# Attention layer on eight cores: another order in the last steps, stores behind moves, buffers cleared earlier

## The chip, the cores and the metric

The kernel runs on the 8 cores of one Trainium2 chip. Each core computes its own eighth of the batch, and no core waits for another. The metric is the device time of the slowest core in microseconds (us). Engines are named as in the profile: PE is TensorE, DVE is VectorE, ACT is ScalarE, POOL is GpSimd, SP is the engine that only issues DMAs here.

## What is computed

```python
Q = jnp.einsum('bnd,hdk->bhnk', x, W_Q)      # x: 512 examples, 64 tokens, 128 features
K = jnp.einsum('bnd,hdk->bhnk', x, W_K)      # 8 heads of 32
V = jnp.einsum('bnd,hdk->bhnk', x, W_V)
scores = jnp.einsum('bhnk,bhmk->bhnm', Q, K) * SCALE
attn = jax.nn.softmax(scores, axis=-1)
ctx = jnp.einsum('bhnm,bhmk->bhnk', attn, V)
ctx = ctx.transpose(0, 2, 1, 3).reshape(x.shape[0], x.shape[1], H * ATT)
return jax.nn.relu(ctx + x @ W_res)
```

## The kernel before

A core has 64 examples, 4096 tokens. A tile is 128 tokens (two examples), a pair is two tiles, and there are 16 pairs, 0 to 15 (`LAST`). Steps 0 to 15 score one pair each, and step 16 is the rest. Every projection is three matmuls of rounded high and low parts (`three_products`), so x and the weights are split first, on DVE, ACT and POOL.

What happens to a pair q:

- PE projects keys and queries, from pair 2 on for two pairs at once (`project_group`), and ACT copies them out of PSUM (`kq_banks`).
- PE makes the scores in two halves of 64 small matmuls (`first_scores`, `second_scores`, line 360). The first half waits until pair q - 1 is off the score banks.
- DVE takes the `maxima`, subtracts them (`shift`, line 612) and transposes 32x32 blocks (`turn_blocks`).
- ACT takes the exponential (`exp`, line 524). For each two of the pairs 0 to 13, sixteen DMAs of 64 KB then move the blocks to where a whole transpose puts them (`move_blocks`, line 188), eight issued by SP and eight by POOL. Pairs 14 and 15 are transposed by PE instead (`transpose`, line 403), and ACT takes the exponential out of PSUM (`exp_turned_by_pe`).
- PE projects V and the residual in six matmuls of 512 columns (`project_vr`, line 304). ACT copies V into `v_blocks` in four pieces, between the ones that sum the probabilities, and the residual into `res_sb` (`copy_vr`, lines 511 and 515). For pair 15 the residual stays in PSUM.
- PE multiplies probabilities and V in 64 matmuls, 32 for pairs 14 and 15 (`attend`, line 426), five steps (`LAG`) after the scores. Contexts share one place, `ctx_banks`, so `attend(q)` waits until DVE has read pair q - 1; pair 13 goes to `kq_banks` and pair 15 to `score_banks`.
- DVE divides by the sums (`context`), POOL adds the residual (`add_residual`, line 269), ACT makes the relu (`finish`, line 539), SP stores (`store`, line 198). For pair 15 DVE adds and makes the relu itself, a tile at a time, and ACT issues the very last store (line 578).

Each engine runs its own list in the order in which the code stands. `CTX_PAIRS` says in which step the contexts of which pairs are made by DVE, POOL, ACT and SP; PE's places are written out in its `step`.

At the start PE runs matmuls on zeros (`keep_busy`, line 434) before its first data are there. POOL clears the four `v_blocks` (line 236) two at a time, sets their ones, and splits the V weights and later tiles of x.

Of the kernel before, what the change touches and what calls it, by code (L numbers as in the profile page):

```python
# [7 lines left out]
def build_attention_program(nc: bass.Bass, x_t: bass.AP, w_t: bass.AP, out: bass.AP):  # L8
# [33 lines left out]
    CTX_PAIRS = {q + LAG: [q] for q in range(PAIRS - 6)}  # L42
    CTX_PAIRS.update({LAST: [LAST - 5, LAST - 4], LAST + 1: [LAST - 3, LAST - 2, LAST - 1, LAST]})
# [4 lines left out]
    SP_BLOCKS, POOL_BLOCKS = range(8), range(8, QB * QB)  # L48
# [3 lines left out]
    with ctx:  # L52
# [139 lines left out]
        @block.sync  # L192
        def _(sp):
            def store(first, tiles, done, count):
                i, u = first // GT % O_RING, first % GT
                rows = out[first * TILE:(first + tiles) * TILE, :].rearrange("(t p) f -> p t f", p=TILE)
                sp.wait_ge(done, count)
                sp.dma_start(rows, out_sb[i][:, u:u + tiles, :]).then_inc(stored[i], 16)

            def step(s):  # L200
                if s % 2 == 0 and s - 1 in DMA_PAIRS:
                    sp.wait_ge(exped, s)
                    move_blocks(sp, (s - 1) // 2, SP_BLOCKS, moved)
                for q in CTX_PAIRS.get(s, []):
                    if q < LAST:
                        store(2 * q, 2, finished, q + 1)

            sp.dma_start(w_in[:, 0:F], w_t[:, 0:F]).then_inc(w_loaded[0], 16)
            sp.dma_start(w_in[:, F:2 * F], w_t[:, F:2 * F]).then_inc(w_loaded[1], 16)
            for i in range(1, len(X_LOADS)):  # L210
                a, b = X_LOADS[i]
                sp.dma_start(x_in[:, a:b], x_t[:, a:b]).then_inc(x_loaded[i], 16)
                if i == 2:
                    sp.dma_start(w_in[:, 2 * F:], w_t[:, 2 * F:]).then_inc(w_loaded[2], 16)
            for s in range(STEPS):
                step(s)
            store(TILES - 2, 1, last_finished, 1)

            groups = TILES // GT
            for i in range(O_RING):  # L220
                stores = 2 * len(range(i, groups, O_RING)) + (1 if (groups - 1) % O_RING == i else 0)
                sp.wait_ge(stored[i], 16 * stores)

        @block.gpsimd
        def _(pool):
# [57 lines left out]


            set_zeros(v_blocks[:2])
# [4 lines left out]
            set_zeros(v_blocks[2:])  # L290
# [5 lines left out]
        def _(pe):  # L296
# [139 lines left out]
            def step(s):  # L436
# [15 lines left out]
                elif s == LAST:  # L452
                    first_scores(s)
                    attend(LAST - 5)
                    project_vr(LAST)
                    attend(LAST - 4)
                    second_scores(s)
                    transpose(LAST - 1)
                else:
                    attend(LAST - 3)  # L460
                    transpose(LAST)
                    for q in (LAST - 2, LAST - 1, LAST):
                        attend(q)

            pe.wait_ge(zeros_set, 1)
            keep_busy(8)
# [8 lines left out]
        def _(act):  # L475
# [64 lines left out]

            def step(s):
                if s >= 2:
                    copy_vr(s - 2)
                if s == LAST:
# [3 lines left out]
                    copy_vr(LAST)  # L548
# [14 lines left out]
            round_x(0)  # L563
            copy_queries(0)
            round_x(1)
# [7 lines left out]
            finish(LAST - 5)  # L573
            exp_turned_by_pe(LAST)
            for q in (LAST - 4, LAST - 3, LAST - 2, LAST - 1):
                finish(q)
            act.wait_ge(last_finished, 2)
# [4 lines left out]
        def _(dve):  # L582
# [81 lines left out]
            def finish_last(u):  # L664
                o = out_sb[LAST // 2 % O_RING][:, 2 + u, :]
                dve.wait_ge(last_added, u + 1)
                nc.vector.tensor_scalar(o, o, 0.0, None, ALU.max).then_inc(last_finished, 1)

# [27 lines left out]
            for q in (LAST - 3, LAST - 2, LAST - 1):  # L696
                context(q)
            for u in range(2):
# [3 lines left out]
                finish_last(u)  # L702
# [26 lines left out]
```

## Time and profile before

| | us |
|---|---|
| three runs | 107.78, 108.17, 109.14 |
| median | 108.17 |
| the profiled execution | 108.67 |
| its spans, cores 0 to 7 | 106.9, 103.4, 102.9, 105.1, 104.6, 104.8, 104.7, 104.6 |
| core 0: PE busy | 95.0 (89%) |
| core 0: DVE busy | 80.1 (75%) |
| core 0: ACT busy | 75.7 (71%) |
| core 0: POOL busy | 65.0 (61%) |

A span runs from a core's first instruction to its last; the time of a run holds the slowest core's span and what lies around it. Busy shares are means over the whole span. A row's "idle before" is how long the engine stood still ahead of it, with the instruction that ended the wait; "issue" means that nothing the profile shows ended it. Rows such as "x64" stand for that many instructions one after the other.

### The profile page before, as it was taken

Reading aid. Unit: us, or ns where it says so; the run is one execution under the profiler, and the core shown is the slowest. Engines: PE = TensorE matmul, PEld = TensorE weight load, DVE = VectorE, ACT = ScalarE, POOL = GpSimd, SP = SyncE. Lnnn points to the kernel's source line nnn. Section 1 sums busy time; section 2 is a strip of 40 time slices with the busy share of each in tenths; the row PEclk is TensorE's granted clock in tenths of the full one; section 3 lists DMA queues with packets and bytes.
Section 4 is the critical chain, followed back from the end, with each engine's and each line's share of the span. In section 5 each row is a group of like instructions: output and inputs, shape, how many; then the busy total and the mean of one; then the engine's idle time right before and its main releaser. Section 6 shows DMA issues by size and latency. Waiting matters only on the chain.

```text
span 106.9 us, 4994 instructions; the slowest of 8 cores (102.9 to 106.9 us)
## 1 busy us (share of the span) xinstructions
PE 95.0 (89%) x2218; PEld 74.3 (70%) x2219; DVE 80.1 (75%) x103; ACT 75.7 (71%) x134; POOL 65.0 (61%) x106
## 2 busy tenths in 40 slices
PE   5998998999999999999999999999999999399600
PEld 2376875778778787878787878787878787288500
DVE  1532999998898989898989898979797923931860
ACT  4115476889889597979797979797979869926220
POOL 7003998498259769935993599419831974404710
PEclk9999999999999999999999999999999999985997
DMA  1789400047117404842483338342943294431453
GB/s 51 211 202 325 184 15 0 6 128 230 41 49 218 132 6 141 252 122 92 126 263 93 123 108 265 92 143 89 283 125 105 69 296 111 121 104 53 149 177 117
DMA packets 10021, 14.48 MB, mean 135 GB/s; under 512 B 2192, under 2 KB 6800, under 8 KB 9872
## 3 DMA queue, kind: packets, MB, share of 16 engines
q1 hardware_dynamic: 7920, 10.23, 30.1%
q0 software_dynamic: 1792, 3.67, 12.6%
q8 instruction: 17, 0.28, 1.2%
q10 hardware_dynamic: 288, 0.26, 0.7%
q14 instruction: 4, 0.03, 0.1%
HBM read 2.62 MB, written 4.19 MB: 64 GB/s over the span
## 4 chain that ended last, share of the span: by engine, by line
PE 76%; DVE 10%; ACT 6%; issue 4%
PE kq_banks L304 21%; PE score_banks L360 18%; PE vr_banks L304 17%; PE ctx_banks L426 12%; PE ctx_banks L434 4%; ACT v_blocks L511 4%; DVE shifted L612 2%; DVE row_max L603 2%; DVE x_hi L671 2%; PE kq_banks L426 2%; PE score_banks L403 1%; DVE turned L627 1%; ACT res_sb L515 1%; PE score_banks L426 1%; DVE context_sb L651 1%
## 5 line engine op out<-in xcount | busy, mean ns | idle before, releaser
L269 POOL TENSOR_TENSOR out_sb<-res_sb,context_sb 128x512 f32<-128x512 f32 x15 | 19.3, 1288 | 17.0 <-DVE context_sb L638 17.0
L188 POOL DMA_DIRECT2D probs_t<-probs x56 | 27.8, 503 | 2.4 <-ACT probs L524 2.4
L511 ACT ACTIVATE v_blocks<-vr_banks 64x256 f32<-64x256 f32 x60 | 23.0, 383 | 5.2 <-PE vr_banks L304 4.7
L603 DVE TENSOR_REDUCE row_max<-score_banks 128x16 f32<-128x1024 f32 x16 | 19.6, 1223 | 8.0 <-PE score_banks L360 8.0
L360 PE MATMUL score_banks<-kT,qT 32*64 32x64 f32 x1024 | 22.2, 223 | 2.1 <-DVE shifted L612 0.5
L360 PEld LDWEIGHTS score_banks<-kT,qT 32*64 32x64 f32 x1024 | 17.8, 132 | 7.5 <-PE score_banks L360 3.4
L252 POOL TENSOR_TENSOR x_lo<-x_in,x_hi 128x256 fp32r<-128x256 f32 x15 | 10.9, 733 | 16.3 <-DVE x_hi L671 9.3
L426 PEld LDWEIGHTS ctx_banks<-v_blocks,probs_t 128*32 128x32 f32 (+1 forms) x864 | 13.8, 111 | 6.4 <-issue 6.3
L426 PE MATMUL ctx_banks<-v_blocks,probs_t 128*32 128x66 f32 (+1 forms) x864 | 16.1, 223 | 2.0 <-issue 2.0
L627 DVE STREAM_TRANSPOSE turned<-shifted 128x1024 f32<-128x1024 f32 x14 | 17.4, 1245 | 0.5
L612 DVE TENSOR_TENSOR shifted<-score_banks,row_max 128x1024 f32<-128x1024 f32 x14 | 17.1, 1224 | 0.5
L524 ACT ACTIVATE probs<-turned 128x1024 f32<-128x1024 f32 x14 | 14.7, 1052 | 0.0
L304 PE MATMUL kq_banks<-x_hi,w_lo 128*128 128x512 f32 (+1 forms) x32 | 14.2, 445 | 0.0
L304 PE MATMUL kq_banks<-x_lo,w_hi 128*128 128x512 f32 (+1 forms) x32 | 12.6, 393 | 0.0
L304 PE MATMUL kq_banks<-x_hi,w_hi 128*128 128x512 f32 (+1 forms) x32 | 12.4, 387 | 0.0
L304 PE MATMUL vr_banks<-w_lo,x_hi 128*128 128x512 f32 x30 | 11.9, 397 | 0.0
L304 PE MATMUL vr_banks<-w_hi,x_lo 128*128 128x512 f32 x30 | 11.7, 390 | 0.0
L304 PE MATMUL vr_banks<-w_hi,x_hi 128*128 128x512 f32 x30 | 11.7, 389 | 0.0
L539 ACT ACTIVATE out_sb<-out_sb 128x512 f32<-128x512 f32 x15 | 9.2, 623 | 3.3 <-POOL out_sb L269 3.3
L638 DVE TENSOR_TENSOR context_sb<-ctx_banks,inv_sum 128x512 f32<-128x512 f32 x14 | 9.7, 691 | 0.5
L493 ACT ACTIVATE qT<-kq_banks 128x1024 f32<-128x1024 f32 x7 | 7.2, 1027 | 3.6 <-PE kq_banks L304 3.6
L489 ACT ACTIVATE kT<-kq_banks 128x1024 f32<-128x1024 f32 x7 | 7.2, 1026 | 3.1 <-PE kq_banks L304 3.1
(62 smaller groups left out, 105.5 us busy)
## 6 DMA issues: line engine op xcount, KB each, us to landing
out<-out_sb SPq DMA_DIRECT2D x15, 256.0 KB, 2.5
probs_t<-probs SPq DMA_DIRECT2D x56, 64.0 KB, 2.8
probs_t<-probs POOLq DMA_DIRECT2D x56, 64.0 KB
x_in<-x_t SPq DMA_DIRECT2D x1, 1024.0 KB, 12.0
x_in<-x_t SPq DMA_DIRECT2D x1, 512.0 KB, 8.6
w_in<-w_t SPq DMA_DIRECT2D x2, 128.0 KB, 3.1
x_in<-x_t SPq DMA_DIRECT2D x1, 256.0 KB, 7.7
w_in<-w_t SPq DMA_DIRECT2D x1, 256.0 KB, 7.8
```

Source lines behind the costliest of these rows:

```text
L188: eng.dma_start(probs_t[g % P_RING][to:to + BLOCK, n, :, :, :].rearrange("p u hp k -> p (u hp k)"), probs[g % 2][BLOCK * n:BLOCK * n + BLO ...
L252: nc.gpsimd.tensor_tensor(x_lo[:, c], x_in[:, c], x_hi[:, c].bitcast(fp32), ALU.subtract).then_inc(x_split, 1)
L269: nc.gpsimd.tensor_tensor(out_sb[i][:, u, :], res_sb[q % R_RING][:, :, :], context_sb[q % C_RING][:, :, :], ALU.add).then_inc(added, 1)
L304: last = nc.tensor.matmul(psum, stationary, moving, start=(n == 0), stop=(n == 2))
L360: last = nc.tensor.matmul(score[j][N * b:N * b + N, u, 2 * c + i, :], qT[q // 2 % 2][rows, c, tok], kT[q // 2 % 2][rows, c, tok], start=Tr ...
L426: last = nc.tensor.matmul(ctx_of(q)[to, u].rearrange("p (j hp) e -> p j hp e", j=2)[:, :, hp, :], stationary, v_blocks[q % V_RING][:, u, n ...
L511: last = nc.scalar.activation(v_blocks[q % V_RING][64 * j:64 * j + 64, :, b, :, j, 0:ATT], v[:, :, j, :, :], ACT.Copy)
L524: nc.scalar.activation(probs[q // 2 % 2][:, :, u, :].rearrange("p c u k -> p c (u k)"), turned[q % 2][:, :, :], ACT.Exp, scale=SCALE).then ...
L603: nc.vector.tensor_reduce(out=row_max[q % 2][:, :], in_=score_banks[:, :].rearrange("p (h k) -> p h k", k=N), axis=AX.X, op=ALU.max).then_ ...
L612: last = nc.vector.tensor_tensor(shifted[q % 2][:, :].rearrange("p (kh h k) -> p h kh k", kh=2, h=2 * H), score_banks[:, :].rearrange("p ( ...
L627: nc.vector.transpose(turned[q % 2][:, :, :].rearrange("p c q -> p (c q)"), shifted[q % 2][:, :]).then_inc(turns_made, 1)
L638: nc.vector.tensor_tensor(context_sb[q % C_RING][:, :, :].rearrange("p u (h k) -> p u h k", h=H), ctx_of(q)[:, :, :, 0:ATT], inv_sum[q % 2 ...
```

## The change

At the start, POOL clears buffers 2 and 3 of V behind the second split of the weights instead of behind the V weights, and sets the ones of all four last. PE runs ten matmuls on zeros instead of eight, and ACT rounds pair 1 of x ahead of the first queries' copy.

In every second step, SP's stores stand behind the moves of that step, and SP issues seven moves and POOL nine. In the last steps, the context of pair 11 goes behind the shift of pair 15 on DVE, POOL and SP, PE's order changes, and the two relus of pair 15 go from DVE to ACT.

```diff
-    CTX_PAIRS = {q + LAG: [q] for q in range(PAIRS - 6)}
-    CTX_PAIRS.update({LAST: [LAST - 5, LAST - 4], LAST + 1: [LAST - 3, LAST - 2, LAST - 1, LAST]})
+    CTX_PAIRS = {q + LAG: [q] for q in range(PAIRS - LAG)}
+    CTX_PAIRS[LAST + 1] = list(range(PAIRS - LAG, PAIRS))
...
-    SP_BLOCKS, POOL_BLOCKS = range(8), range(8, QB * QB)
+    SP_BLOCKS, POOL_BLOCKS = range(7), range(7, QB * QB)
...
                 if s % 2 == 0 and s - 1 in DMA_PAIRS:
                     sp.wait_ge(exped, s)
                     move_blocks(sp, (s - 1) // 2, SP_BLOCKS, moved)
-                for q in CTX_PAIRS.get(s, []):
-                    if q < LAST:
-                        store(2 * q, 2, finished, q + 1)
+                for q in CTX_PAIRS.get(s - 1, []):
+                    store(2 * q, 2, finished, q + 1)
...
             set_zeros(v_blocks[:2])
+
+            pool.wait_ge(w_split, 2)
+            set_zeros(v_blocks[2:])
             rest_x(1)
             rest_x(2)
             rest_x(3)
             split_vr_weights()
-            set_zeros(v_blocks[2:])
             set_ones()
...
                     first_scores(s)
                     attend(LAST - 5)
+                    second_scores(s)
+                    attend(LAST - 4)
+                    transpose(LAST - 1)
                     project_vr(LAST)
-                    attend(LAST - 4)
-                    second_scores(s)
-                    transpose(LAST - 1)
                 else:
                     attend(LAST - 3)
+                    attend(LAST - 2)
                     transpose(LAST)
-                    for q in (LAST - 2, LAST - 1, LAST):
-                        attend(q)
+                    attend(LAST - 1)
+                    attend(LAST)
...
-            keep_busy(8)
+            keep_busy(10)
...
+            def finish_last(u):
+                o = out_sb[LAST // 2 % O_RING][:, 2 + u, :]
+                act.wait_ge(last_added, u + 1)
+                nc.scalar.activation(o, o, ACT.Relu).then_inc(last_finished, 1)
...
-                    copy_vr(LAST)
...
             round_x(0)
+            round_x(1)
             copy_queries(0)
-            round_x(1)
...
             finish(LAST - 5)
+            copy_vr(LAST)
             exp_turned_by_pe(LAST)
             for q in (LAST - 4, LAST - 3, LAST - 2, LAST - 1):
                 finish(q)
+            for u in range(2):
+                finish_last(u)
...
-            def finish_last(u):
-                o = out_sb[LAST // 2 % O_RING][:, 2 + u, :]
-                dve.wait_ge(last_added, u + 1)
-                nc.vector.tensor_scalar(o, o, 0.0, None, ALU.max).then_inc(last_finished, 1)
...
-                finish_last(u)
```

PE's order in steps 15 and 16 before, from the first half of the scores of pair 15 to the attention of pair 13 (`vr_banks` rows are V products of pair 15, `probs_t2` is pairs 10 and 11, `probs_t0` 12 and 13, `probs_t1` 14 and 15, `identity` rows are transposes):

```order
L360 MATMUL score_banks<-kT1,qT1 64x64 x16
L426 MATMUL ctx_banks<-v_blocks2,probs_t2 32x2x33 x32
L304 MATMUL vr_banks<-w_lo,x_hi 128x512
L304 MATMUL vr_banks<-w_hi,x_lo 128x512
L304 MATMUL vr_banks<-w_hi,x_hi 128x512
...
L426 MATMUL ctx_banks<-v_blocks3,probs_t2 32x2x33 x32
L360 MATMUL score_banks<-kT1,qT1 64x64 x16
L403 MATMUL kq_banks<-identity,shifted0 128x128 x8
L426 MATMUL ctx_banks<-v_blocks0,probs_t0 32x2x33 x32
L403 MATMUL score_banks<-identity,shifted1 128x128 x8
L426 MATMUL kq_banks<-v_blocks1,probs_t0 32x2x33 x32
```

The same stretch in the changed kernel, to the attention of pair 14:

```order
L363 MATMUL score_banks<-kT1,qT1 64x64 x16
L429 MATMUL ctx_banks<-v_blocks2,probs_t2 32x2x33 x32
L363 MATMUL score_banks<-kT1,qT1 64x64 x16
L429 MATMUL ctx_banks<-v_blocks3,probs_t2 32x2x33 x32
L406 MATMUL kq_banks<-identity,shifted0 128x128 x8
L307 MATMUL vr_banks<-w_lo,x_hi 128x512
L307 MATMUL vr_banks<-w_hi,x_lo 128x512
L307 MATMUL vr_banks<-w_hi,x_hi 128x512
...
L429 MATMUL ctx_banks<-v_blocks0,probs_t0 32x2x33 x32
L429 MATMUL kq_banks<-v_blocks1,probs_t0 32x2x33 x32
L406 MATMUL score_banks<-identity,shifted1 128x128 x8
L429 MATMUL ctx_banks<-v_blocks2,probs_t1 64x2x33 x16
```

The six V products stand behind the transposes of pair 14, the scores' second half ahead of the attention of pair 11, and the attention of pair 13 ahead of the transposes of pair 15.

SP's list before, from the moves of pairs 10 and 11 on (`probs_t` rows are moves, `out` rows are stores of pairs 7, 8, 9, 10 and 11, and so on):

```order
L188 DMA probs_t2<-probs1 32x512 x8
L198 DMA out<-out_sb0 128x2x256
L198 DMA out<-out_sb1 128x2x256
L188 DMA probs_t0<-probs0 32x512 x8
L198 DMA out<-out_sb1 128x2x256
L198 DMA out<-out_sb2 128x2x256 x2
L198 DMA out<-out_sb0 128x2x256 x2
```

The same in the changed kernel:

```order
L188 DMA probs_t2<-probs1 32x512 x7
L198 DMA out<-out_sb0 128x2x256 x2
L188 DMA probs_t0<-probs0 32x512 x7
L198 DMA out<-out_sb1 128x2x256 x2
L198 DMA out<-out_sb2 128x2x256 x2
L198 DMA out<-out_sb0 128x2x256 x2
```

The store of pair 8 stood between the two groups of moves, with a wait for its relu; now the last moves come ahead of it.

ACT's list before, from the copy of pair 14's V on (`kq_banks` and `vr_banks` are V of pairs 14 and 15, `probs_t1` exponentials, `out_sb` relus):

```order
L511 ACTIVATE v_blocks2<-kq_banks 64x2x4x32 x4
L515 ACTIVATE res_sb4<-kq_banks 128x512
L539 ACTIVATE out_sb1<-out_sb1 128x512
L511 ACTIVATE v_blocks3<-vr_banks 64x2x4x32 x4
L530 ACTIVATE probs_t1<-kq_banks 128x512 x2
L539 ACTIVATE out_sb2<-out_sb2 128x512
L530 ACTIVATE probs_t1<-score_banks 128x512 x2
L539 ACTIVATE out_sb2<-out_sb2 128x512
L539 ACTIVATE out_sb0<-out_sb0 128x512 x2
L539 ACTIVATE out_sb1<-out_sb1 128x512
L578 DMA out<-out_sb1 128x256
```

The same in the changed kernel:

```order
L515 ACTIVATE v_blocks2<-kq_banks 64x2x4x32 x4
L519 ACTIVATE res_sb4<-kq_banks 128x512
L543 ACTIVATE out_sb1<-out_sb1 128x512
L534 ACTIVATE probs_t1<-kq_banks 128x512 x2
L543 ACTIVATE out_sb2<-out_sb2 128x512
L515 ACTIVATE v_blocks3<-vr_banks 64x2x4x32 x4
L534 ACTIVATE probs_t1<-score_banks 128x512 x2
L543 ACTIVATE out_sb2<-out_sb2 128x512
L543 ACTIVATE out_sb0<-out_sb0 128x512 x2
L543 ACTIVATE out_sb1<-out_sb1 128x512
L548 ACTIVATE out_sb1<-out_sb1 128x256 x2
L589 DMA out<-out_sb1 128x256
```

The copy of pair 15's V (`v_blocks3`) moved behind the exponentials of pair 14 and the relu of pair 10, and two relus of half size stand ahead of the last store.

## Rows read from the trace of the kernel before

**Rows 1.** The cores: span in us, mean granted TensorE clock

```profile
core 0: 106.9 us, clock 0.977
...
core 3: 105.1 us, clock 0.986
```

**Rows 2.** Stretches, core 0: us, busy (x instructions) by engine, PEclk, DMA share, GB/s

```profile
23.50:81.50 58.00, 57.06 (x1456) 45.50 (x1460) 51.19 (x62) 49.62 (x87) 39.62 (x63) 1.00 0.48 144
93.70:98.40 4.70, 4.64 (x138) 4.08 (x140) 0.95 (x2) 2.23 (x4) 1.28 (x1) 0.66 0.19 62
```

**Rows 3.** Timeline, core 0, start: start, us, engine line operation [idle before, releaser]

```profile
1.27 3.60 PE L434 MATMUL ctx_banks<-zeros 128*128 128x512 bf16 x8 [1.27 <-DVE zeros L689]
...
7.55 0.61 PE L434 MATMUL ctx_banks<-zeros 128*128 128x512 bf16 x2
...
13.62 2.29 DVE L671 CAST x_hi<-x_in 128x256 fp32r<-128x256 f32 x2
13.71 2.05 POOL L236 MEMSET v_blocks<- 128x1056 f32 x2
...
18.44 1.47 PE L360 MATMUL score_banks<-kT,qT 32*64 32x64 f32 x64 [0.53 <-DVE shifted L612]
```

**Rows 4.** Timeline of core 3, the scores of pair 2

```profile
19.14 1.46 PE L360 MATMUL score_banks<-kT,qT 32*64 32x64 f32 x64 [0.49 <-DVE shifted L612]
```

**Rows 5.** Timeline of core 0, around the last moves (SPq, POOL: issuing)

```profile
82.41 1.05 ACT L524 ACTIVATE probs<-turned 128x1024 f32<-128x1024 f32 x1
...
83.75 3.93 POOL L188 DMA_DIRECT2D probs_t<-probs  x8
...
84.00 0.38 SPq L198 DMA_DIRECT2D out<-out_sb  x1
...
84.42 5.77 SPq L188 DMA_DIRECT2D probs_t<-probs  x8
```

**Rows 6.** Timeline of core 0, the tail

```profile
86.28 1.14 PE L426 MATMUL ctx_banks<-v_blocks,probs_t 128*32 128x66 f32 x64
...
87.53 1.57 ACT L511 ACTIVATE v_blocks<-kq_banks 64x256 f32<-64x256 f32 x4 [0.94 <-issue]
...
89.11 0.60 ACT L515 ACTIVATE res_sb<-kq_banks 128x512 f32<-128x512 f32 x1
...
93.75 1.14 PE L426 MATMUL ctx_banks<-v_blocks,probs_t 128*32 128x66 f32 x64 [2.05 <-issue]
...
103.58 0.35 ACTq L578 DMA_DIRECT2D out<-out_sb  x1
```

**Rows 7.** DMA queues, core 0, 90.9 to 92.5: packets, MB, share of 16 engines

```profile
q8 instruction: 1, 0.02, 6.2%
```

**Rows 8.** Timeline of core 1, the tail

```profile
86.24 1.58 ACT L511 ACTIVATE v_blocks<-kq_banks 64x256 f32<-64x256 f32 x4 [0.95 <-issue]
...
93.29 1.57 PE L426 MATMUL kq_banks<-v_blocks,probs_t 128*32 128x66 f32 x64
...
95.78 1.11 PE L426 MATMUL score_banks<-v_blocks,probs_t 128*64 128x66 f32 x32
95.97 2.49 POOL L269 TENSOR_TENSOR out_sb<-res_sb,context_sb 128x512 f32<-128x512 f32 x2 [1.44 <-DVE context_sb L638]
...
96.29 0.69 DVE L638 TENSOR_TENSOR context_sb<-ctx_banks,inv_sum 128x512 f32<-128x512 f32 x1
...
98.49 0.63 ACT L539 ACTIVATE out_sb<-out_sb 128x512 f32<-128x512 f32 x1 [0.59 <-POOL out_sb L269]
...
100.00 0.35 ACTq L578 DMA_DIRECT2D out<-out_sb  x1
```

**Rows 9.** Casts of x, core 0: ns min/median/max, first and last start

```profile
L671 DVE CAST x_hi<-x_in x12: 250/252/1227, 13.6 to 64.9; 128x256 fp32r<-128x256 f32 x12
```

**Rows 10.** Chain that ended last, core 0: start, us, what

```profile
21.49 1.36 PE vr_banks L304 x6
```

**Rows 11.** Timeline of core 7, in attention 13

```profile
95.25 0.78 PE L426 MATMUL kq_banks<-v_blocks,probs_t 128*32 128x66 f32 x38 [0.94 <-issue]
```

More of the change, by code:

```diff
@@ L216, in _ @@
                 step(s)
+            for q in CTX_PAIRS[LAST + 1]:
+                if q < LAST:
+                    store(2 * q, 2, finished, q + 1)
             store(TILES - 2, 1, last_finished, 1)
@@ L695, in _ @@
                 step(s)
-            for q in (LAST - 3, LAST - 2, LAST - 1):
+            for q in range(LAST - 4, LAST):
                 context(q)
```

## The prediction

> **What bounds the kernel now.** I read the spans of the cores first. Core 0 ends last at 106.9 us and core 3 next at 105.1 [rows 1]; the run's time of 108.67 is core 0's span and 1.8 around it. This execution is 0.5 above the median of 108.17, so my sum starts from 108.67 and its result is set against 108.17. "Pair q" below is a pair of 128-token tiles, 15 the last.
>
> The table of windows comes second. From 23.5 to 81.5 TensorE is busy 57.06 of 58.00 us [rows 2]: nothing that the change does to DMA, DVE or ACT there can shorten it, and it issues the same matmuls. So the time can only move at the start, in the last steps (from 84), and after the last matmul.
>
> The timeline of core 0's start comes third. DVE's two casts of x (`round_x`) take 2.29 while POOL clears two V buffers for 2.05 beside them; the maxima of pair 1 and its shift are late, and TensorE waits 0.53 for the shift before the scores of pair 2 [rows 3]. Core 3 waits 0.49 in the same place [rows 4].
>
> The tail comes fourth. The moves of pairs 12 and 13 (probabilities turned by DMA) need `exp(13)`, which ends at 82.41 + 1.05 = 83.46. POOL starts its eight at 83.75, but SP first issues the store of pair 8 at 84.00, which waited for a relu that ACT does after `exp(13)`; SP's eight moves start at 84.42 and are issued until 90.19 [rows 5]. The attention of pair 12 on core 0 then starts at 93.75 after 2.05 us in which TensorE stands still [rows 6]. The wait is listed under "issue", and of the semaphores that this matmul waits for only the moves can be that late. In 90.9 to 92.5 one packet of the instruction queue keeps one of the 16 DMA engines busy for the whole window (6.2% of 16 engines) [rows 7], just when the last moves should land; I read it as the thing that held them up. After the wait the granted clock falls: 93.7 to 98.4 averages 0.66 of full speed, so half speed for two thirds of it [rows 2]. Core 1, 1.29 ahead by the copy of pair 14 on ACT (86.24 against 87.53), has neither the wait nor the slow stretch and issues its last store at 100.00, which is 101.29 on core 0's clock; core 0 does so at 103.58 [rows 6, 8]. The disturbance therefore costs 2.3 us.
>
> **The change part by part, on core 0.**
>
> *Start.* V buffers 2 and 3 are cleared behind the second split of the weights, in time where POOL waits for x anyway. A cast takes 0.25 in the median of all twelve [rows 9], so two fall from 2.29 to 0.5, the shift stops being late and the 0.53 goes [rows 3]. What is late next is TensorE itself. Setting the ones now falls beside the casts; even if it blocked them fully, the maxima must wait for the scores of pair 1 anyway, so 0. The swap of two roundings on ACT is hidden while ACT waits for the first queries: 0. Two more fillers cost 3.60 / 8 = 0.45 each at that stage [rows 3]: between 0 (TensorE would have waited for weights) and 0.9. The two fillers at 7.55 take 0.61, 0.3 each: what is pushed behind by 0.9 runs in part at that faster pace, so I take 0.35. Start: -0.53 + 0.35 = about -0.15, with bounds -0.5 and +0.4.
>
> *Moves.* SP starts them 0.9 earlier (83.5 instead of 84.42), because the store now stands behind them, and issues seven instead of eight at 5.77 / 8 = 0.72 each: done at 88.55 instead of 90.19. POOL issues nine at 3.93 / 8 = 0.49: done 0.5 later, at 88.2 [rows 5]. The last issue is 1.6 earlier in all. Queued behind the moves now: the store of pair 8, whose buffer nobody needs before pair 14. On POOL, the additions wait for DVE by then. Cost 0.
>
> *TensorE's order in the last steps.* The six V products of pair 15 go from between the attentions of pairs 10 and 11 to behind the transposes of pair 14. I lay the new order out with durations of the rows. Attention 10 starts at 86.28 [rows 6] and runs some 1.1; the second half of the scores takes 0.7, but attention 11 needs pair 10's context off its bank, which DVE has about 1.2 after TensorE goes on (96.29 + 0.69 against 95.78) [rows 8]: 88.55. So 0.45 us of TensorE stands bare where the V products covered it. Attention 11 to 89.65. The transposes of pair 14 need ACT's copy, done at 89.11 + 0.60 [rows 6]: 89.75 to 90.8. V products 1.36 [rows 10]: 92.15. Attention 12 has its moves by then even if it starts as long after SP's last issue as now (93.75 - 90.19 = 3.56 [rows 5, 6]): 88.55 + 3.56 = 92.1. So the wait of 2.05 is gone and its cover is the V products. Attentions 12 and 13 to 94.35, transposes of pair 15 to 95.4 (their shift is long done), attention 14 to 96.4, where attention 15 starts. Core 1's row, moved by 1.29, has it at 97.07. Undisturbed, the order thus wins 0.7.
>
> *A wait that the order does not show.* On core 7, attention 13 stops in the middle for 0.94 under "issue", with no semaphore in it [rows 11]; on core 1 the same attention takes 1.57 instead of the 1.14 of a whole attention on core 0 [rows 6, 8]. Such a stop fits instructions that have not arrived. The new order reaches that spot about 1.3 earlier. If the instructions arrive when they did, attention 15 cannot start before 98.0 (core 1's attention 13 goes on at about 94.15, that is 95.45, then half an attention, transposes, attention 14); if they come as much earlier, at 96.4. No row decides; I take the middle, 97.2, less the start's 0.15: 97.05. The Trainium skill, "Runtime: NRT & Kernel Launch", Instruction fetch mechanics, says the sequencer fetches the next block while it executes the current one, so that crossing a boundary is mostly hidden; by that, 96.25 would hold. Core 7's 0.94 speaks against it.
>
> *Relus of pair 15 on ACT.* They leave DVE, each half as large as ACT's relu of 0.63 [rows 8], but ACT must first do the relu of pair 14. Counted from the start of attention 15: context of 14 at 1.20, POOL's addition 2.49 / 2 = 1.25 with gaps to 2.55, relu 0.63 to 3.25, two half relus to 4.1 (each between half of 0.63 and all of it; I take 0.41, near the half). Core 1 needs 100.00 - 95.78 = 4.22 now [rows 8]. So this wins 0.1; with whole relus it loses 0.3.
>
> *Sum.* Core 0's last store at 97.05 + 4.1 = 101.15 instead of 103.58 [rows 6]: -2.4, span 104.5. Core 3 (105.1) wins its 0.49 at the start, its fillers lying in a wait for x, and 0.1 at the end: 104.5. The slowest is then 104.5, with 1.8 around it **106.3 us**: 2.2% under the profiled execution, 1.7% under the median. The bounds of attention 15 (96.25 to 98.0) alone make 105.5 to 107.2.
>
> **Rivals.** *Instructions arrive in time.* Attention 15 at 96.25, core 0 at 103.7, core 3 as much: 105.5. For it: in the middle of the kernel TensorE has no such wait. Against: [rows 8, 11]. The skill's page just named would give this one.
>
> *Instructions arrive when they did.* 98.0, so 105.4 of span: 107.2. For it: the wait is in cores 1 and 7 already. Against: an earlier boundary may ask for the next block earlier.
>
> *The moves are late all the same.* The instruction packet [rows 7] or nine moves of POOL hold them beyond 92.15 by about two, so attention 12 waits as now and starts at 94.15. Then the instructions have arrived, attention 15 starts at 98.25 with the start's 0.15 off, 1.2 later than mine: 107.5. Against: 1.6 earlier in issue.
>
> *Slower: the granted clock falls.* Place: attentions 11 to 13. The bare 0.45 and a stop for instructions add up to a wait like core 0's 2.05, after which the clock went to half. Price: two thirds of 4.7 at half speed, 1.6 [rows 2], and the wait, 1.3 more than mine: 106.3 + 2.9 = 109.2. It decides from a wait of about 2; core 7's 0.94 did not bring it. Against: it needs one stop twice as long as the longest seen.
>
> **How the numbers follow.** Forecast (106.3) 0.42; instructions in time (105.5) 0.18; instructions as before (107.2) 0.20; moves late (107.5) 0.12; clock falls (109.2) 0.08. The range leaves out the last and the lower edge of the first rival: 105.0 to 108.2. Over 2% faster means under 106.0, about what a measurement of this kernel can tell from no change: all but a little of the first rival and half of the forecast, 0.37. Over 2% slower is above 110.3: part of the last, 0.04. The rest, 0.59, is within 2%. The kernel before varied from 107.78 to 109.14, which is why the forecast's edge cannot be called.
>
> **What would show it.** Right: on every core the casts of x take about 0.25 each and no wait of TensorE for the shift stands before the scores of pair 2; the first score starts 0.1 to 0.4 later; SP's last moves start within 0.2 of `exp(13)`'s end; attention 12 starts right behind the V products with no wait; transposes of pair 15 wait for nothing; the granted clock stays full to the last matmul; ACT's last three relus stand back to back. Wrong: a wait of TensorE over 1 us in attentions 11 to 13 (the second rival), before attention 12 (the third), or a granted clock under 1 between 90 and 97 (the fourth); a slowest core whose start is late by over 1 us would also put the time outside, and nothing here would have foreseen it.

## The result, and the profile after

| | before | changed |
|---|---|---|
| median, us | 107.92 (9 runs) | 108.69 (9 runs) |
| lowest to highest, us | 107.02 to 109.14 | 108.35 to 108.96 |
| ratio, 95% interval | | 1.0088, 1.0064 to 1.0112 |
| beside each other on another chip, us | 107.11 | 108.42, ratio 1.0126, 1.0094 to 1.0158 |

The change makes the kernel about 1% slower. Forecast was 106.3 in a range up to 108.2. The profiled execution takes 108.96. Ratios leave out slow runs, such as those over 1.5% above the fastest of the same kernel: the profiled execution of the kernel before (108.67) is one, and so are seven of the twelve runs of `mixed_shift61`.

The cores of the changed kernel (span in us, mean granted clock), against [rows 1]:

```profile
core 0: 106.4 us, clock 0.982
...
core 4: 107.1 us, clock 0.980
```

Core 0 gained only 0.5, and core 4, at 104.6 before, is now the slowest. The start, in the timeline of core 0, against [rows 3]:

```profile
1.27 4.45 PE L437 MATMUL ctx_banks<-zeros 128*128 128x512 bf16 x10 [1.27 <-DVE zeros L695]
...
14.13 0.55 DVE L677 CAST x_hi<-x_in 128x256 fp32r<-128x256 f32 x2
...
18.23 1.48 PE L363 MATMUL score_banks<-kT,qT 32*64 32x64 f32 x64
```

On core 0 the wait for the shift is gone and two casts take 0.55; no core waits for the shift there now. All twelve casts (ns min/median/max), against [rows 9]:

```profile
L677 DVE CAST x_hi<-x_in x12: 249/252/380, 14.1 to 64.7; 128x256 fp32r<-128x256 f32 x12
```

The last moves on core 0, against [rows 5]:

```profile
82.22 1.05 ACT L528 ACTIVATE probs<-turned 128x1024 f32<-128x1024 f32 x1
...
83.29 5.89 SPq L188 DMA_DIRECT2D probs_t<-probs  x7
...
83.56 4.42 POOL L188 DMA_DIRECT2D probs_t<-probs  x9
```

SP starts 0.02 behind the end of `exp(13)` at 83.27 and is done at 89.18. The tail of TensorE on core 0, against [rows 6]: attention 10, attention 11 in two pieces, attention 12, attention 13 in two pieces, attention 15, and ACT's last store.

```profile
86.08 1.14 PE L429 MATMUL ctx_banks<-v_blocks,probs_t 128*32 128x66 f32 x64
...
88.42 0.90 PE L429 MATMUL ctx_banks<-v_blocks,probs_t 128*32 128x66 f32 x48 [0.57 <-DVE context_sb L649]
...
90.06 0.44 PE L429 MATMUL ctx_banks<-v_blocks,probs_t 128*32 128x66 f32 x16 [0.74 <-issue]
...
92.84 1.14 PE L429 MATMUL ctx_banks<-v_blocks,probs_t 128*32 128x66 f32 x64
...
93.79 0.65 PE L429 MATMUL kq_banks<-v_blocks,probs_t 128*32 128x66 f32 x32
...
95.43 0.67 PE L429 MATMUL kq_banks<-v_blocks,probs_t 128*32 128x66 f32 x32 [0.99 <-issue]
...
98.04 1.11 PE L429 MATMUL score_banks<-v_blocks,probs_t 128*64 128x66 f32 x32
...
101.95 0.35 ACTq L589 DMA_DIRECT2D out<-out_sb  x1
```

Attention 12 has no wait. But attention 11 starts behind a wait of 0.57 for the context on DVE, and stops after 48 of its 64 matmuls for 0.74 under "issue"; attention 13 stops after 32 for 0.99. Seven of the eight cores have both stops. On core 4 the second is the longest:

```profile
93.60 0.65 PE L429 MATMUL kq_banks<-v_blocks,probs_t 128*32 128x66 f32 x32
...
96.03 0.67 PE L429 MATMUL kq_banks<-v_blocks,probs_t 128*32 128x66 f32 x32 [1.79 <-issue]
```

Core 7 has only the first, of 1.33, and its transposes of pair 14 then run at half speed (timeline, and a stretch as [rows 2]):

```profile
89.50 0.67 PE L429 MATMUL ctx_banks<-v_blocks,probs_t 128*32 128x66 f32 x16 [1.33 <-issue]
90.10 1.97 PE L406 MATMUL kq_banks<-identity,shifted 128*128 128x128 f32 x8
```

```profile
90.10:92.70 2.60, 2.60 (x13) 2.43 (x11) 0.95 (x2) 1.19 (x3) 1.27 (x1) 0.50 0.24 75
```

Ahead of the stop of attention 13 on core 0 (94.44 to 95.43), the DMA queues carry a packet of instructions between 92.6 and 94.1 (packets, MB, share of 16 engines), against [rows 7]:

```profile
q8 instruction: 1, 0.02, 5.5%
```

That is 5.5% of 16 times 1.5 us, or 1.3 us for one packet. It ends at 93.98, and the next matmul comes 1.45 later, at 95.43. On core 4 the packet runs from 93.08 to 94.71, and the next matmul comes at 96.03. So it is with all fifteen stops of this execution: the matmuls go on 1.1 to 1.5 us behind the end of such a packet. Last, the stores of core 0 (timeline):

```profile
91.63 1.29 POOL L271 TENSOR_TENSOR out_sb<-res_sb,context_sb 128x512 f32<-128x512 f32 x1 [1.94 <-DVE context_sb L649]
...
96.72 1.09 ACT L534 ACTIVATE probs_t<-score_banks 128x512 f32<-128x512 f32 x2 [2.21 <-PE score_banks L406]
...
97.69 1.67 ACT L543 ACTIVATE out_sb<-out_sb 128x512 f32<-128x512 f32 x3
...
98.35 3.87 SPq L198 DMA_DIRECT2D out<-out_sb  x5
```

POOL has the sum of pair 11 ready at 92.92, but its relu stands on ACT behind the exponentials of pair 15, so the relus of pairs 11, 12 and 13 come together at 97.69 and SP issues five stores from 98.35 on. ACT issues the last store at 101.95, and the span ends 4.45 later; before, it was 3.3 later (103.58 to 106.9).

### The profile page after: what moved, and what is told of

Read it like the earlier page. It is cut to its first block, busy times and chain, and to the rows that moved or that the text cites. A ratio compares the mean times of both kernels' runs of the same rounds, so it can differ in the third digit from the quotient of the medians.

```text
span 107.1 us, 4999 instructions; the slowest of 8 cores (105.4 to 107.1 us)
## 1 busy us (share of the span) xinstructions
PE 93.9 (88%) x2220; PEld 73.4 (69%) x2221; DVE 77.6 (72%) x101; ACT 76.1 (71%) x136; POOL 68.7 (64%) x113
## 4 chain that ended last, share of the span: by engine, by line
PE 86%; issue 3%; DVE 2%; ACT 2%; POOLq 1%
PE kq_banks L307 24%; PE vr_banks L307 21%; PE score_banks L363 20%; PE ctx_banks L429 14%; PE ctx_banks L437 5%; DVE context_sb L649 1%; POOLq L52 1%; PE kq_banks L429 1%; PE score_banks L406 1%; PE kq_banks L406 1%; ACT out_sb L543 1%; ACT out_sb L548 1%; ACT qT L486 1%; DVE inv_sum L643 1%; DVE zeros L695 0%
## 5 line engine op out<-in xcount | busy, mean ns | idle before, releaser
L188 POOL DMA_DIRECT2D probs_t<-probs x63 | 31.3, 504 | 3.2 <-ACT probs L528 3.2
```

Source lines behind the costliest of these rows:

```text
L188: eng.dma_start(probs_t[g % P_RING][to:to + BLOCK, n, :, :, :].rearrange("p u hp k -> p (u hp k)"), probs[g % 2][BLOCK * n:BLOCK * n + BLO ...
```

## The experiments

Three theories. **Theory 1, stores bunch**: the late relus make a heap of stores that outlasts the last matmul. **Theory 2, instructions**: TensorE stops at fixed counts of instructions, and the new order puts too few long matmuls ahead of those counts. **Theory 3, the start**: the two more matmuls on zeros cost what the cleared buffers win. Ratios are to the kernel before on the same chip, where its median was 106.95 to 107.11; a median of an experiment is set against that. Stops are given as the idle time in the rows; some expectations count them about 0.2 longer.

### Does the order cost, or something else?

`old_tail`: the changed kernel with the order of the last steps undone.

```diff
-                    second_scores(s)
-                    attend(LAST - 4)
-                    transpose(LAST - 1)
                     project_vr(LAST)
+                    attend(LAST - 4)
+                    second_scores(s)
+                    transpose(LAST - 1)
...
                     attend(LAST - 3)
-                    attend(LAST - 2)
                     transpose(LAST)
-                    attend(LAST - 1)
-                    attend(LAST)
+                    for q in (LAST - 2, LAST - 1, LAST):
+                        attend(q)
```

(and `CTX_PAIRS`, the contexts behind the loop and `copy_vr(LAST)` as before).

> The changed kernel with the order of the last steps undone on all engines (V products of pair 15, second scores, transposes, the context of pair 11, the copy of pair 15's V), and the moves, stores, start and relus as changed. If the new order of the last steps is what costs (on the seven cores without the long wait the stretch from the scores of pair 2 to the last matmul went from about 79.7 to 80.8 us), the time falls by about 1, to 107.6 or under. If the order wins 0.7 undisturbed, as the forecast had it, and the loss is elsewhere (the start, the moves), the time rises to about 109.4.

Measured: 106.36, ratio 0.9935 (0.9905 to 0.9965), the lowest ratio of all runs, under both kernels. `order_only` is the reverse, that order alone put into the kernel before:

> The kernel before with the new order of the last steps alone (V products of pair 15, second scores, attention 13 ahead of the transposes of pair 15, the context of pair 11 and the copy of pair 15's V later), with start, moves, stores and relus as before. If the order is what costs, and the other parts together win what the run without the order showed (0.9935), ratio 1.009 / 0.9935 = 1.015 or, as the other parts alone gave 1.001, 0.998 and 0.999, 1.010 to 1.012. If the order costs only together with another part (moves, stores behind them), ratio 1.00.

Measured: 108.96, ratio 1.0176 (1.0133 to 1.0219). So the new order costs 1.85 us by itself, and the rest of the change takes 0.5 to 0.7 of it back (108.96 less 108.42 of the changed kernel on that chip; 0.65% of 107). TensorE on core 0 of `old_tail`: attention 11, the transposes of pair 15, attentions 13 and 15.

```profile
88.23 1.14 PE L429 MATMUL ctx_banks<-v_blocks,probs_t 128*32 128x66 f32 x64
...
92.86 1.09 PE L406 MATMUL score_banks<-identity,shifted 128*128 128x128 f32 x8 [0.79 <-DVE shifted L628]
...
93.89 1.14 PE L429 MATMUL kq_banks<-v_blocks,probs_t 128*32 128x66 f32 x64
...
95.94 1.11 PE L429 MATMUL score_banks<-v_blocks,probs_t 128*64 128x66 f32 x32
```

No attention stops, on any core. The one wait left is that for the shift of pair 15, 0.79 here and 0.50 to 0.79 on all cores (its second scores come late in this order). On core 4 of `order_only` attention 13 stops longest of all, and a stretch (as [rows 2]) shows what follows:

```profile
93.10 0.74 PE L426 MATMUL kq_banks<-v_blocks,probs_t 128*32 128x66 f32 x34
...
96.22 0.80 PE L426 MATMUL kq_banks<-v_blocks,probs_t 128*32 128x66 f32 x30 [2.38 <-issue]
```

```profile
96.20:101.40 5.20, 5.18 (x102) 4.60 (x101) 1.73 (x4) 2.75 (x5) 1.27 (x1) 0.67 0.09 28
```

After 2.38 us without a matmul the granted clock is 0.67 in the mean, so half speed for two thirds of 5.2 us. That is the fourth rival's mechanism. In the profile of the changed kernel it came on core 7, behind its stop of 1.33; core 0's clock stayed full to the last matmul.

### What makes TensorE stop?

`turn_between`: the transposes of pair 15 go back between attentions 12 and 13.

```diff
                     attend(LAST - 3)
-                    attend(LAST - 2)
                     transpose(LAST)
+                    attend(LAST - 2)
```

> The changed kernel with the transposes of pair 15 between the attentions of pairs 12 and 13, as before the change, and all else as changed. Theory 2, instructions: eight transposes (1.0 us) then run while the next block of instructions is fetched, the stop in attention 13 falls from 1.0 to 1.8 to under 0.6, the last matmul comes about 1.0 earlier, the exponentials of pair 15 and with them the heap of stores too: time about 107.6. If the stop has another cause, it stays as long, and the time stays at 108.7 or, by the earlier exponentials alone, falls by under 0.5.

Measured: 107.22, ratio 1.001 (0.9984 to 1.0037). On core 0 (end of attention 11, transposes of pair 15, attentions 13 and 15):

```profile
88.86 0.44 PE L429 MATMUL ctx_banks<-v_blocks,probs_t 128*32 128x66 f32 x16 [0.72 <-issue]
...
92.71 1.10 PE L406 MATMUL score_banks<-identity,shifted 128*128 128x128 f32 x8
...
93.74 1.30 PE L429 MATMUL kq_banks<-v_blocks,probs_t 128*32 128x66 f32 x64
...
95.95 1.11 PE L429 MATMUL score_banks<-v_blocks,probs_t 128*64 128x66 f32 x32
```

Attention 13 runs in 1.30 where it was 2.31 with its stop (95.43 + 0.67 - 93.79). The stop in attention 11, ahead of the edit, stays at 0.72. In attention 13 a stop is left on two of eight cores, 0.46 on core 4 and 0.21 on core 3. `shift61` leaves the order and adds instructions at the start:

```diff
-            keep_busy(10)
+            keep_busy(7)
+            for _ in range(64):
+                nc.tensor.matmul(ctx_banks[0:32, 0:32], zeros[:, 0:32], zeros[:, 0:32], start=True, stop=True)
```

> The changed kernel with the ten matmuls on zeros at the start made into seven and 64 tiny ones of 32 columns (about the same time), so that every later instruction of TensorE stands 61 matmuls further on in its list. Theory 2, instructions: the two stops of TensorE, 0.5 to 0.8 us in attention 11 and 1.0 to 1.8 in the middle of attention 13, sit at fixed counts of instructions; both leave these places, the V products and transposes then cover the fetch, the last attention starts 1.5 to 2 us earlier, and the time falls to about 107.0. A rival, a semaphore or a unit that these two attentions wait for: the stops stay at the same matmuls of attentions 11 and 13, and the time stays at 108.7.

Measured: 107.98, ratio 1.0064 (1.003 to 1.0099). Core 3, attentions 11, 13 and 14:

```profile
88.86 1.14 PE L429 MATMUL ctx_banks<-v_blocks,probs_t 128*32 128x66 f32 x64 [0.57 <-DVE context_sb L651]
...
93.39 1.11 PE L429 MATMUL kq_banks<-v_blocks,probs_t 128*32 128x66 f32 x64
...
95.45 1.03 PE L429 MATMUL ctx_banks<-v_blocks,probs_t 128*64 128x66 f32 x27
...
96.95 0.39 PE L429 MATMUL ctx_banks<-v_blocks,probs_t 128*64 128x66 f32 x5 [0.46 <-issue]
```

Both stops left their places on all eight cores, and on four of them one came in attention 14 (0.32 to 0.98). Neither a semaphore nor a buffer of attentions 11 and 13 can do that: the stops go by count. The time fell less than the expected 107.0: core 1, the slowest in this profile, stopped for 1.22 in the second scores as well.

The count can be read from `relus_only` (below), which has the old order: the second scores of pair 15 and attention 13 on core 5.

```profile
89.00 0.45 PE L360 MATMUL score_banks<-kT,qT 32*64 32x64 f32 x12
...
89.73 0.56 PE L360 MATMUL score_banks<-kT,qT 32*64 32x64 f32 x20 [0.29 <-issue]
...
93.89 0.65 PE L426 MATMUL kq_banks<-v_blocks,probs_t 128*32 128x66 f32 x26
...
95.23 0.78 PE L426 MATMUL kq_banks<-v_blocks,probs_t 128*32 128x66 f32 x38 [0.68 <-issue]
```

From the stop after 12 of the second scores' 32 matmuls to that after 26 of attention 13: 20 scores, 8 transposes, 64 of attention 12, 8 transposes and 26 make 126. In the changed kernel, from the stop in attention 11 to that in attention 13: 16 + 8 + 6 + 64 + 32 = 126 again. (A half of the scores is 32 rows of the trace; the description of the kernel before has 64, which is both halves.)

What ends a stop is a packet of instructions. In the profiles of the two kernels (the changed one twice), of the five experiments with another order or count and of `relus_only`, 82 stops stand in the middle of scores and attentions of the tail. Each ends 0.9 to 1.6 us behind such a packet, whether it lasted 0.2 or 2.4 us.

`mixed` is a third order, with long matmuls ahead of both places:

```diff
                     second_scores(s)
+                    project_vr(LAST)
                     attend(LAST - 4)
                     transpose(LAST - 1)
-                    project_vr(LAST)
...
                     attend(LAST - 3)
-                    attend(LAST - 2)
                     transpose(LAST)
+                    attend(LAST - 2)
```

> The changed kernel with a third order on TensorE: scores' first half, attention 10, scores' second half, V products of pair 15, attention 11, transposes of pair 14, attention 12, transposes of pair 15, attentions 13 to 15. Theory 2, instructions: large matmuls stand behind both places where the next block of instructions is asked for, so neither attention 11 nor 13 stops, and the V products cover the 0.57 for which attention 11 waits for DVE's context; against the run with the transposes between (ratio 1.001) TensorE's last matmul comes about 1.0 earlier, so the ratio to the kernel before is about 0.992. If the stops come from the attentions' own semaphores or buffers, they stay, and the ratio is 1.000 to 1.004.

Measured: 106.89, ratio 0.9993 (0.9971 to 1.0015). The expected 0.992 was missed. Attention 11's wait for the context is down to 0.15 to 0.18 and the stop in attention 11 is gone; over its runs the mean core takes 104.13 us, as in `old_tail` (104.15). But on four of eight cores attention 13 still stops for 0.78 to 1.06, here on core 5:

```profile
92.38 0.56 PE L429 MATMUL kq_banks<-v_blocks,probs_t 128*32 128x66 f32 x24
...
94.00 0.79 PE L429 MATMUL kq_banks<-v_blocks,probs_t 128*32 128x66 f32 x40 [1.06 <-issue]
```

The slowest core takes 105.12 in the mean of the runs, against 104.69 of `old_tail`; in the profiled execution it is core 1, with a stop of 0.78. `mixed_shift61` adds the 61 matmuls to it:

> The third order (V products between the scores' second half and attention 11, transposes of pair 15 between attentions 12 and 13; ratio 0.9993, with a stop of 1.0 to 1.3 us in attention 13 on four of eight cores) with seven large and 64 tiny matmuls on zeros instead of ten large ones at the start, 61 further on in TensorE's list. Theory 2, instructions: the block of 128 matmuls that ended in attention 13 now runs from the scores' second half over V products and transposes, so the stop leaves attention 13 on all cores and the slowest core gains up to 1: ratio 0.991 to 0.994, as good as or better than the run with the old order (0.9935). If stops come at other places instead (in attention 14, as the first shifted run had on three cores, 0.5 to 1.2), 0.997 to 1.000.

Measured: ratio 1.008 (1.0033 to 1.0127), median of all twelve runs 109.10. In the profiled execution (109.66) the stop left attention 13 on all cores and came in the second scores of pair 15, on three cores by 1.22 to 1.49. Core 4:

```profile
88.03 0.56 PE L363 MATMUL score_banks<-kT,qT 32*64 32x64 f32 x20
...
90.05 0.45 PE L363 MATMUL score_banks<-kT,qT 32*64 32x64 f32 x12 [1.46 <-issue]
```

This expectation missed: here the shift moved the stops and did not remove them.

### What do the stores cost?

`relu11_early`, the changed kernel with one relu moved:

```diff
+            finish(LAST - 4)
             exp_turned_by_pe(LAST)
-            for q in (LAST - 4, LAST - 3, LAST - 2, LAST - 1):
+            for q in (LAST - 3, LAST - 2, LAST - 1):
                 finish(q)
```

> The changed kernel with one edit on ACT: the relu of pair 11 (whose sum POOL has ready near 92.9 us) stands ahead of the exponentials of pair 15 instead of behind them. Theory 1, stores bunch: in the changed kernel the stores of pairs 11 to 15 (1152 KB) all start behind the exponentials of pair 15, near 98.3, and drain at some 205 KB a us; one store of 256 KB less in that heap ends the drain up to 1.2 us earlier, and the time falls by 0.7 to 1.2, to about 107.7. Theory 2, instructions alone: the end comes from TensorE's last matmul, which this edit does not move, so the time stays at 108.7 (within 0.2).

Measured: 107.76, ratio 1.0056 (1.0034 to 1.0078), about as theory 1 had it; but it ran on another chip than the changed kernel, whose interval (1.0064 to 1.0112) it overlaps. `no_mid_stores` takes three stores away and leaves those rows of the output out:

```diff
-            for q in CTX_PAIRS[LAST + 1]:
-                if q < LAST:
-                    store(2 * q, 2, finished, q + 1)
+            store(2 * (LAST - 1), 2, finished, LAST)
```

> The changed kernel without the stores of pairs 11, 12 and 13 (768 of the 1152 KB that go out last; these rows of the output are left out). Theory 1, stores bunch: from TensorE's last matmul to the last landing the changed kernel takes 6.1 us in the mean of its cores, of which 3.0 go to the issue of the last store; without the heap that store lands 2.0 behind its issue, so the stretch falls to about 5.0 and the ratio from 1.009 to about 0.999. If the heap costs nothing, the ratio stays at 1.009. Either way it is a floor for what another order of the stores can bring.

Measured: ratio 1.0082 (1.005 to 1.0113), on another chip than the changed kernel's 1.0088, so it decided nothing. Both were run again side by side:

> The changed kernel itself, on the chip on which the next three run, since the runs so far stood on other chips. If the chips are alike for it, ratio 1.009. If this chip shows it at about 1.015 (its cores' spans in its profile were 0.7 us longer in the mean than those of the run without the middle stores), the heap of stores is worth 0.6%.

> The changed kernel without the stores of pairs 11, 12 and 13 (these rows of the output are left out), beside the changed kernel on one chip. Theory 1, stores bunch: 0.5 to 1.0 us under the changed kernel, the mean core by as much. If the heap costs nothing, the same within 0.2 us.

Measured: 108.42 with the stores, 107.90 without (ratios 1.0126 and 1.0079). The heap costs 0.5 us. The last steps of core 0 to about SP's last landing, with the stores and without (stretches, as [rows 2]):

```profile
98.20:104.50 6.30, 0.49 (x18) 0.35 (x13) 2.52 (x7) 1.95 (x5) 1.26 (x1) 0.82 0.98 205
```

```profile
98.00:102.84 4.84, 0.46 (x16) 0.32 (x12) 2.48 (x7) 1.92 (x5) 1.26 (x1) 0.82 0.26 90
```

With them the DMA engines are busy 98% of 6.3 us at 205 GB/s, without them 26%. Once the order is mended there is little left to win: `mixed_relu11` and `old_tail_relu11` are those two kernels with the relu of pair 11 early.

> The same, with the relu of pair 11 ahead of the exponentials of pair 15 on ACT. Theory 1, stores bunch: another 0.3 to 0.6 us off, as the heap of stores behind these exponentials is 256 KB smaller: ratio about 0.988. If the heap no longer matters once TensorE ends earlier, the same time as the run without it, within 0.2 us.

> The run with the old order of the last steps (ratio 0.9935) with the relu of pair 11 ahead of the exponentials of pair 15. Theory 1: in that order the exponentials come 1 to 2 us earlier than in the changed kernel, so the heap is smaller (stretch from the last matmul to the last landing 5.3, floor 5.0): at most 0.3 us more, ratio 0.991. If the relu delays the exponentials on which attention 15 waits: 0.995 or over.

Measured: ratio 0.9988 (0.9958 to 1.0019) beside 0.9993 for `mixed`, and 0.9965 (0.9936 to 0.9995) beside 0.9935 for `old_tail`, which ran on another chip: no difference shown in either.

### The other parts, one at a time

`start_only`, `moves_only` and `relus_only` are the kernel before with one part of the change; `moves_relus` has two. `old_tail_fillers8` is `old_tail` with `keep_busy(8)`.

> The kernel before with the start alone changed: V buffers 2 and 3 cleared early, pair 1 of x rounded ahead of the copy of the first queries, ten matmuls on zeros. Theory 3, the start: TensorE's wait of 0.5 for the shift of pair 1 goes on the cores that have it (four of eight in the profile of before), and two more matmuls cost about 0.4 on the others: the mean core gains about 0.15 and the slowest about as much, ratio 0.997 to 1.001. If the fillers cost their whole 0.9 on every core: 1.004; if they cost nothing: 0.995.

> The kernel before with the moves alone changed: SP's stores behind its moves, seven moves on SP and nine on POOL. If the late last moves bound the kernel before on every core, as the forecast read them on core 0 (a wait of 2.05 there), the time falls by about 1.5 to 2, ratio 0.983. If that wait is one core's in one execution and the other cores wait for something else, the time stays, ratio 0.997 to 1.001.

> The kernel before with the two relus of pair 15 on ACT instead of DVE, and nothing else. From the last matmul to the issue of the last store the kernel before takes 3.3 us (core 1), the changed one 3.0: 0.3 off, ratio 0.997. The forecast had 0.1 (0.999); if ACT's relu of pair 14 holds them up, 1.001.

> The kernel before with the moves, the stores behind them and the relus on ACT, without the new start and the new order. If the start gives nothing (alone it was 1.001), the same as the run with the old order, ratio 0.994 to 0.996; if the start's cleared buffers are part of that gain, 0.997 to 0.999.

> The run with the old order of the last steps (ratio 0.9935) with eight matmuls on zeros at the start instead of ten. Theory 3, the start: the two more cost 0.3 to 0.4 us on cores whose weights are there in time, so without them 0.991; if TensorE's clock rises later without them, or the weights come later anyway, 0.993 to 0.995.

| run | ratio | 95% interval |
|---|---|---|
| `start_only` | 1.0012 | 0.9988 to 1.0036 |
| `moves_only` | 0.9978 | 0.9950 to 1.0005 |
| `relus_only` | 0.9990 | 0.9964 to 1.0017 |
| `moves_relus` | 0.9979 | 0.9953 to 1.0005 |
| `old_tail_fillers8` | 0.9951 | 0.9924 to 0.9978 |

None of the three parts differs from no change by itself; together (`old_tail`) they gain 0.65%. `moves_relus` lies in the branch in which the start is part of that gain, but its interval overlaps that of `old_tail`, so this stays open. On theory 3, `start_only` came out as expected, and leaving the two fillers out of `old_tail` won nothing that shows (0.9951 against 0.9935). Late moves did not bound the kernel before: `moves_only` wins at most 0.5%, where taking away a wait of 2.05 on every core would have won 1.9%.

The profiles show something else of the moves. In the old order with the old moves (the kernel before, `start_only`, `relus_only`), attention 13 has a stop in a row of its own on 17 of 24 cores, 0.27 to 1.33 us. With the new moves (`moves_only`, `moves_relus`, `old_tail`, `old_tail_relu11`, `old_tail_fillers8`) it has one on 1 of 40, of 0.37. Core 2 of `start_only`, and core 0 of `moves_only`:

```profile
94.09 0.56 PE L427 MATMUL kq_banks<-v_blocks,probs_t 128*32 128x66 f32 x24
95.97 0.79 PE L427 MATMUL kq_banks<-v_blocks,probs_t 128*32 128x66 f32 x40 [1.33 <-issue]
```

```profile
93.88 1.14 PE L428 MATMUL kq_banks<-v_blocks,probs_t 128*32 128x66 f32 x64
```

So the transfers and stores of SP and POOL seem to bear on when instructions come. These are single profiles, and how they do it is not shown.

## Why the prediction was wrong, point by point

**What bounds the kernel.** "The disturbance therefore costs 2.3 us" is true of that execution, and the sum started there. It is not what the median holds. Over 32 runs of the kernel before on one chip, core 0 averages 104.4 us, the mean of all cores, and the slowest core of a run 105.2; no run had one over 105.9. The table of spans had shown it: six of the eight cores stood between 102.9 and 104.8. This step failed first: for the mean core, the forecast's span of 104.5 was no gain. Nor had SP's late issue made the wait of 2.05. On core 3 of the same execution SP's moves were issued until 85.10 + 5.20 = 90.30, later than on core 0, and attention 12 started at 92.32 without a wait:

```profile
85.10 5.20 SPq L188 DMA_DIRECT2D probs_t<-probs  x8
...
92.32 1.14 PE L426 MATMUL ctx_banks<-v_blocks,probs_t 128*32 128x66 f32 x64
```

The reading of [rows 7] fits that: on core 3 no packet of instructions falls between 89.4 and 92.9. But the wait on core 0 also ends 1.2 us behind the end of such a packet (92.55 to 93.75), as the stops do, though it stands 28 matmuls past the place that the count gives; whether moves or instructions ended it is not settled.

**Start.** -0.15 with bounds -0.5 and +0.4: `start_only` measured 0.12%, +0.13 us, between them, and its interval holds no change too. Casts, shift and their wait went as said on core 0. The first score came 0.5 later (8.39 to 8.90) instead of 0.35, as both fillers cost 0.85 at the slow pace (3.60 to 4.45).

**Moves.** Right in place: SP done at 89.18 (said 88.55), POOL at 87.98 (said 88.2), attention 12 without a wait. Its worth was mis-sized, as above; that fewer stops for instructions go with it, as the profiles above have it, was not thought of.

**TensorE's order.** The bare 0.45 at attention 11 came as 0.57. "Undisturbed, the order thus wins 0.7" is the step that decided: it loses 1.85 (`order_only`, heap of stores included). Left out was a stop in attention 11, and the V products and the transposes of pair 15 were taken as work that can stand anywhere, though they are what runs while the next instructions come (with the transposes back, attention 13 took 1.30 instead of 2.31).

**A wait that the order does not show.** Seen, and sized too small by 1.0. I took the middle, 97.05; core 0 started attention 15 at 98.04, the 98.0 of the rival in which the instructions arrive when they did. By the Trainium skill, "Runtime: NRT & Kernel Launch", Instruction fetch mechanics, crossing a boundary is mostly hidden; before, that held from 23.5 to 81.5 (57.06 of 58.00 us busy, [rows 2]), where long projections stand in every step. In the tail the trace disagrees: 0.74 and 0.99 on core 0, up to 1.79 on core 4. The measurement decides.

**Relus on ACT.** Said 4.1 from attention 15 to the last store's issue, measured 3.91; alone 0.9990, with an interval that holds both the forecast's 0.1 and nothing.

**Stores, "Cost 0".** Wrong: the stretch behind the last issue was taken as fixed, and it grew from 3.3 to 4.45 on core 0; over the runs the heap costs 0.5. The cause was in the code: relus of pairs 11 to 13 behind exponentials that the new order makes later.

So core 0 of the profiled execution takes the forecast's 104.5, plus 1.0 for attention 15, less 0.2 for the relus, plus 1.15 behind the last issue: 106.45, and 106.4 was measured.

**Rivals.** "Slower: the granted clock falls" named the right place, attentions 11 to 13, and the right cause, the bare wait and a stop. In the changed kernel's profile it came true on core 7 alone, which at 106.2 is not the slowest; on the other seven cores the two stops do without it. Ahead of it TensorE had stood there for 0.57 and then for 1.33. "Instructions arrive when they did" gave attention 15's start on core 0 and, for the whole, 107.2; it had the heap of stores and the other cores' longer stops still to come. "The moves are late all the same" and "instructions arrive in time" did not occur.

What stays open: why a packet of instructions comes late, how the moves bear on it, and why the same program stops on four cores and not on the others. Queues full of transfers were not tried apart.

## What to carry to other kernels

Compare all cores and several runs before a wait is taken as the kernel's: a sum that starts from the worst core of one execution counts a gain that the median has not to give. In a tail of many small matmuls, long ones (projections, transposes) left between them can cover the wait for instructions; they did so in `old_tail` and `turn_between`, and only in part in `mixed`. When a stop under "issue" sits in the middle of a group of like matmuls, count matmuls from one such stop to the next. When an order is changed, follow each output to its store: what waits on a shared engine behind later work starts its transfer late.

## What was not expected of the hardware

Stops of up to 2.4 us without a semaphore recur 126 matmuls apart in two orders, move when 61 matmuls are added 85 us earlier, and end 0.9 to 1.6 us behind a packet of instructions. Which cores have them differs between profiles of one order, and the slowest of eight cores can lose more than the mean one: with `order_only` the slowest took 107.17 in the mean, 1.9 over the kernel before, and the mean core 105.90, 1.5 over it.
